# Attention: value products by row halves, and the heads' deviations inverted by a power on GpSimd

## The chip, the cores and the metric

The kernel runs on one core of a Trainium2 chip. The metric is the device time in microseconds (us) of one execution. Engines are named as in the profile: PE is TensorE (PEld its weight loads), DVE VectorE, ACT ScalarE, POOL GpSimd, SP SyncE.

## The reference

A model of two layers on 2048 tokens (32 sequences of 64) of 256 channels. The first layer is a recurrence over time and a feed-forward net with ternary weights; the second an attention stage and a routed feed-forward net. Only the attention is touched, and there only this:

```python
q = _ln(fp8_linear(ln_out, wq), qln_w, qln_b)        # 16 heads of 128
k = _ln(fp8_linear(ln_out, wk), kln_w, kln_b)        # 8 groups of 128
v = fp8_linear(ln_out, wv)
core = _gqa(q, k, v)                                 # softmax(q k / sqrt(128)) v, 64 x 64 scores per head
qx = _ln(fp8_linear(ln_out, wqx), qxln_w, qxln_b)
kx, vx = split(cond @ w_kv_x);  kx = _ln(kx, kxln_w, kxln_b)
xout = _gqa(qx, kx, vx)
catq = _div_clamp_fp8(concat([core, xout]), proj_smooth)
x = x + catq @ wproj * scale
```

`_ln` subtracts each head's mean (the kernel has done this in the weights) and divides by the root of the variance plus 1e-5. `_gqa` has two query heads to a group.

## The kernel before

One program of several stages after each other: the recurrence, the ternary net, the quantised layer norm, `attention_stage` for the self attention, the same function for the cross attention, and the routed net. In `attention_stage` a tile is 128 tokens (two sequences of 64, one in the partitions 0 to 63 and one in 64 to 127). A unit is two groups of one tile, that is four query heads (512 columns), two key heads and two value heads; a tile has four units (`UT`), a stage 64. Every engine runs its own list of steps, one unit a step, and in one step works on several units that are in different phases (`units(i, o, 0, 1, 2, ...)` are the unit of the step and those one, two, ... before it). The order within a step is the order of the code; engines wait for each other by counting semaphores (`wait_unit(..., u.before(k))` waits until unit u-k has passed).

A unit passes through: PE makes q (`q_bank`, L1401) and k, v (`kv_bank`; in the cross stage L1425); ACT squares q and k (L1353, L1355) and copies v; DVE sums the squares (L1245) and makes the variance (L1246); ACT takes Ln (L1368) and Exp with -0.5 (L1370), and DVE makes one Newton step in three small instructions (L1261, L1264, L1267), which gives `r6`; DVE scales q and k to `qn`, `kn` (L1291, L1296); PE transposes them (L1437, L1443), ACT takes them out as `qT`, `kT` (L1360, L1363); PE makes the scores (L1479), DVE their maxima (L1252), ACT four exponentials with their sums (L1384), DVE the reciprocals (L1327), POOL the product `pn` (L1213); PE transposes `pn` (L1464), ACT copies it into the block-diagonal `pT` in two halves of 64 partitions (L1375), whose other blocks stay zero from one memset; PE multiplies values and `pT` (L1485); DVE scales the result into bf16 `yb` (L1332), rounds it to fp8 in four dependent instructions (L1274, L1277, L1282, L1286), POOL makes `cat` from that (L1208), PE projects (L1455), and each fourth step DVE adds to `x_res` (L1312; in the cross stage also statistics, L1316).

```python
pT = sb("pT", [P, GU, HPG, 2, S])
if pv.live:
    pe.wait_ge(pT_ready, pv.count(2, 2))
    for g in range(GU):
        last = nc.tensor.matmul(po_ps[:, g * HPG * P:(g + 1) * HPG * P],
                                v_s[pv.o % 4][:, g * D:(g + 1) * D],
                                pT[:, g].rearrange("p h b s -> p (h b s)"), start=True, stop=True)
```

PE's step before: k and v of the unit one back, the transposes of qn and kn of the unit two back, the projection (five back), the transpose of pn (three back), q of the step's own unit, the scores (two back), the value products (three back). DVE's step m scales qn of unit m after the maxima of unit m-1, and the transpose of qn of unit m stands in PE's step m+2, while the scores of unit m-1 end PE's step m+1. On POOL there are also the conversions of the next tile (L1190, L1193, L1195), one step in four, and in the self stage the centring of the cross weights (L718, L720), in the other three.

## Time and profile before

| | us |
|---|---|
| median of 3 runs (1149.92 to 1151.87) | 1151.28 |
| the profiled execution | 1148.86 |
| its span in the trace | 1147.0 |
| PE busy (78% of the span) | 898.3 |
| DVE busy (79%) | 909.2 |
| ACT busy (65%) | 746.6 |
| POOL busy (34%) | 393.1 |

The self stage's units run from about 285 to 645, the cross stage's from about 668 to 1056. In the table of 40 slices PE is at nine tenths or more through both, with the TensorE clock fully granted. A reader takes from such a profile first the stretches with their busy engines, then one step of each engine in the timeline (start, length, what it waited for), since a stage of equal steps costs its period times their number. "x8" behind an operation is the number of records; a float32 matmul leaves two.

### The profile page before, as it was taken

How to read it: one execution, taken by the hardware profiler on the slowest of the kernel's cores; microseconds unless marked ns; L12 is line 12 of the kernel's file. 1: busy time of each engine (PE TensorE's matmuls, PEld its weight loads, DVE VectorE, ACT ScalarE, POOL GpSimd, SP SyncE). 2: the span in 40 equal slices, each digit the busy share in tenths (PEclk: the TensorE clock that was granted, in tenths of full speed). 3: DMA queues.
4: the chain of work that ended last, by engine and by line, in shares of the span. 5: the costliest groups of instructions: out<-in, count | busy, mean ns of one | idle time of the engine just before them, and what ended most of it. 6: DMA issues, size and time to landing. Idle time of an engine off the chain costs nothing. (4 is left out here: it accounts for less than half of the span.)

```text
span 1147.0 us, 22788 instructions
## 1 busy us (share of the span) xinstructions
PE 898.3 (78%) x6366; PEld 820.7 (72%) x6366; DVE 909.2 (79%) x2442; ACT 746.6 (65%) x2599; POOL 393.1 (34%) x500
## 2 busy tenths in 40 slices
PE   3720066621999999999999379999999999997738
PEld 3620033321899999999999269999999999996627
DVE  7989989877788888888888458888888888886461
ACT  3445034363888888888888457777777777775303
POOL 0008910000244444444443543333334333333024
PEclk9855569755999999999999789999999999999559
DMA  6021200001100000000000210000000000000400
GB/s 223 1 92 57 72 0 1 0 0 64 48 2 1 0 0 0 0 0 0 0 0 0 79 50 5 6 10 5 5 5 5 9 5 5 0 0 1 152 19 19
DMA packets 18265, 26.94 MB, mean 23 GB/s; under 512 B 1264, under 2 KB 15408, under 8 KB 17456
## 3 DMA queue, kind: packets, MB, share of 16 engines
q1 hardware_dynamic: 17840, 25.41, 6.5%
q0 software_dynamic: 384, 1.05, 0.3%
q8 instruction: 18, 0.29, 0.1%
q14 instruction: 23, 0.19, 0.1%
HBM read 23.83 MB, written 2.62 MB: 23 GB/s over the span
## 5 line engine op out<-in xcount | busy, mean ns | idle before, releaser
L1208 POOL TENSOR_TENSOR c_cat<-c_tb,c_mb 128x512 fp32r<-128x512 bf16 x64 | 74.7, 1167 | 228.9 <-DVE c_tb L1286 228.9
L1208 POOL TENSOR_TENSOR s_cat<-s_tb,s_mb 128x512 fp32r<-128x512 bf16 x64 | 74.3, 1161 | 178.6 <-DVE s_tb L1286 178.6
L1384 ACT ACTIVATE c_p<-c_kT_sc_ps,c_nmax 128x64 f32<-128x64 f32 x256 | 76.8, 312 | 79.4 <-DVE c_nmax L1252 79.4
L1384 ACT ACTIVATE s_p<-s_kT_sc_ps,s_nmax 128x64 f32<-128x64 f32 x256 | 76.8, 312 | 39.6 <-DVE s_nmax L1252 39.6
L1401 PE MATMUL s_q_ps<-wq,s_xqf 128*128 128x512 f32 x256 | 76.7, 422 | 32.9 <-POOL s_xqf L1190 32.9
L1401 PE MATMUL c_q_ps<-wq,c_xqf 128*128 128x512 f32 x256 | 76.8, 423 | 16.4 <-DVE wv L645 16.4
L1455 PE MATMUL s_pj_ps<-wp,s_cat 128*128 128x256 f32 x512 | 77.7, 294 | 2.9 <-POOL s_cat L1208 2.9
L1455 PE MATMUL c_pj_ps<-wp,c_cat 128*128 128x256 f32 x512 | 77.2, 293 | 2.9 <-POOL c_cat L1208 2.9
L1245 DVE TENSOR_REDUCE c_v<-c_sq 128x6 f32<-128x768 f32 x64 | 61.0, 953 | 16.2 <-ACT c_sq L1355 15.1
L1401 PEld LDWEIGHTS s_q_ps<-wq,s_xqf 128*128 128x128 f32 x256 | 44.3, 193 | 39.2 <-POOL s_xqf L1190 33.3
L1479 PEld LDWEIGHTS s_kT_sc_ps<-s_kT,s_qT 128*128 128x128 f32 x512 | 66.6, 191 | 7.4 <-ACT s_qT L1360 1.4
L1479 PEld LDWEIGHTS c_kT_sc_ps<-c_kT,c_qT 128*128 128x128 f32 x512 | 66.8, 191 | 6.7 <-issue 0.9
L1485 PE MATMUL c_po_ps<-c_pT,c_v 128*128 128x256 f32 x256 | 70.3, 397 | 0.9 <-ACT c_pT L1375 0.9
L1485 PE MATMUL s_po_ps<-s_pT,s_v 128*128 128x256 f32 x256 | 70.1, 397 | 0.9 <-ACT s_pT L1375 0.9
L1245 DVE TENSOR_REDUCE s_v<-s_sq 128x6 f32<-128x768 f32 x64 | 61.0, 953 | 9.5 <-ACT s_sq L1355 5.9
L1455 PEld LDWEIGHTS s_pj_ps<-wp,s_cat 128*128 128x128 f32 x512 | 65.3, 191 | 3.8 <-POOL s_cat L1208 3.6
L1455 PEld LDWEIGHTS c_pj_ps<-wp,c_cat 128*128 128x128 f32 x512 | 65.1, 191 | 3.8 <-POOL c_cat L1208 3.6
L1425 PE MATMUL c_kv_ps<-wk,c_ctxp 128*128 128x256 f32 x384 | 67.7, 312 | 0.0
L1479 PE MATMUL s_kT_sc_ps<-s_kT,s_qT 128*128 128x64 f32 x512 | 64.3, 268 | 0.8 <-ACT s_kT L1363 0.8
L1479 PE MATMUL c_kT_sc_ps<-c_kT,c_qT 128*128 128x64 f32 x512 | 64.2, 268 | 0.3 <-ACT c_kT L1363 0.2
L948 PE MATMUL tf_xT_ps<-identb,tf_xq 128*128 128x128 bf16 x32 | 5.1, 249 | 71.0 <-DVE tf_cur L853 71.0
L1401 PEld LDWEIGHTS c_q_ps<-wq,c_xqf 128*128 128x128 f32 x256 | 44.6, 195 | 22.6 <-DVE wv L645 16.6
(361 smaller groups left out, 2985.0 us busy)
## 6 DMA issues: line engine op xcount, KB each, us to landing
x_res<-in_x SPq DMA_DIRECT2D x4, 512.0 KB, 5.4
vT<-in_ctxT SPq DMA_DIRECT2D x2, 1024.0 KB, 9.9
tf_work<-in_wqT SPq DMA_DIRECT2D x2, 1024.0 KB, 6.2
tf_work<-in_wprojT SPq DMA_DIRECT2D x2, 1024.0 KB, 5.4
w_work<-in_wqxT SPq DMA_DIRECT2D x2, 1024.0 KB, 6.6
w_work<-in_wkvxT SPq DMA_DIRECT2D x2, 1024.0 KB, 8.1
c_ctx<-in_ctxT SPq DMA_DIRECT2D x16, 128.0 KB, 2.3
w_work<-in_wprojT SPq DMA_DIRECT2D x2, 1024.0 KB, 5.7
```

Source lines behind the costliest of these rows:

```text
L948: last = nc.tensor.transpose(xT_ps[:, h * P:(h + 1) * P], xq[par][:, h * P:(h + 1) * P], identb[:])
L1208: nc.gpsimd.tensor_tensor(cat[out8.o % 2][:], tb[:], mb[:], ALU.subtract).then_inc(cat_ready, 1)
L1245: norm(nc.vector.tensor_reduce(v6[:], sq[:].rearrange("p (h d) -> p h d", d=D), AX.X, ALU.add))
L1384: nc.scalar.activation(pe_s[:, a * S:(a + 1) * S], sc_ps[:, a * S:(a + 1) * S], ACT.Exp, bias=nmax[:, a:a + 1], accum_out=psum_s[:, a:a + ...
L1401: last = nc.tensor.matmul(out_ap, x_col(h), w_pair[part][:, h, c0:c1], start=(n == 0), stop=(n == 2 * KC - 1))
L1425: last = nc.tensor.matmul(kv[:, c:c + KW], ctx_p[tp][xp][:, h, :], w[wpart][:, h, cols], start=(n == 0), stop=(n == 3 * KC - 1))
L1455: last = nc.tensor.matmul(pj_ps[:, 0:C], cat[pj.o % 2][:, a * P:(a + 1) * P], wp[part][:, gpj * HU + a, :], start=(gpj == 0 and a == 0 and ...
L1479: last = nc.tensor.matmul(sc_ps[:, a * S:(a + 1) * S], qT[:, a * P:(a + 1) * P], kT[:, g * P + b * S:g * P + (b + 1) * S], start=True, sto ...
L1485: last = nc.tensor.matmul(po_ps[:, g * HPG * P:(g + 1) * HPG * P], v_s[pv.o % 4][:, g * D:(g + 1) * D], pT[:, g].rearrange("p h b s -> p ( ...
```

## The change

The value products no longer use a block-diagonal `pT`. Each matmul takes 64 rows (one sequence) of v and of the transposed pn, 128 columns (two heads), and writes one of two banks, one for each sequence; so four matmuls of 64 rows by 128 columns stand for two of 128 by 256. The two banks are the unit's q bank and a middle bank that holds the transposed pn (`qo_ps`, `out_banks`). Therefore the value products wait for qn of the unit two before PE's step, and q waits until `yb` of four units back is read. On PE they move from the end of the step to behind the k and v products of the next; the transposes of kn move behind the projection, q before the transpose of pn. `pT` is one copy by ACT (no memset). On ACT the Ln and Exp are gone, and the square of q stands behind the copy of pT instead of at the step's start. The power `v6 ** -0.5` is one POOL instruction at the head of POOL's step, and DVE's three Newton instructions are gone. On DVE `yb` comes before the reciprocals, and the last rounding instruction comes before the maxima. A constant in the recurrence (`K_BOUND`, 32.0 to 26.5) changes too, with no instruction added or removed.

```diff
-K_BOUND = 32.0
+K_BOUND = 26.5
-        pT = sb("pT", [P, GU, HPG, 2, S])
+        pT = sb("pT", [P, GU * P])
-        q_ps = [psum(f"q_ps{i}", [P, QW]) for i in range(2)]
+        qo_ps = psum("qo_ps", [P, 3, 512])
+        q_ps, po_ps = [qo_ps[:, 2 * i, :] for i in range(2)], qo_ps[:, 1, :]
+        def out_banks(u):
+            return qo_ps[:, u.o % 2:u.o % 2 + 2, 0:HU * S]
...
+                    if u.live:
+                        pool.wait_ge(var_ready, u.count(1, 1))
+                        wait_unit(pool, kn_ready, u.before(1))
+                        nc.gpsimd.tensor_tensor(r6[:], v6[:], minus_half[:], ALU.pow).then_inc(r_ready, 1)
...
-                        chain(nc.scalar.activation(l6[:], v6[:], ACT.Ln))
-                        wait_unit(act, r_ready, u.before(1))
-                        nc.scalar.activation(g6[:], l6[:], ACT.Exp, scale=-0.5).then_inc(rs_ready, 1)
-                        for b in range(2):
-                            rows = slice(b * S, (b + 1) * S)
-                            nc.scalar.activation(pT[rows, :, :, b, :], po_ps[rows, 0:GU * P].rearrange(
-                                "p (g h s) -> p g h s", g=GU, h=HPG), ACT.Copy).then_inc(pT_ready, 1)
+                        nc.scalar.activation(pT[:], po_ps[:, 0:GU * P], ACT.Copy).then_inc(pT_ready, 1)
...
+                    if pv.live:
+                        pe.wait_ge(pT_ready, pv.count(1, 1))
+                        pe.wait_ge(qn_ready, min(pv.n + 3, UNITS) if pv.static else pv.count(1, 3))
+                        for g in range(GU):
+                            for b in range(2):
+                                rows = slice(b * S, (b + 1) * S)
+                                last = nc.tensor.matmul(out_banks(pv)[:, b, g * P:(g + 1) * P],
+                                                        v_s[pv.o % 4][rows, g * D:(g + 1) * D],
+                                                        pT[rows, g * P:(g + 1) * P], start=True, stop=True)
+                        last.then_inc(pv_done, 1)
...
+                        wait_unit(pe, y_ready, u.before(4))
```

PE's order in a step of the self stage, before (s_po_ps holds the transposed pn, then the value products; s_kT_sc_ps the transposed kn, then the scores; REGISTER_ALU and ISA are counters of the sequencer):

```order
L1401 MATMUL s_q_ps<-wq,s_xqf 128x512 [waits s_qn_ready]
L1401 MATMUL s_q_ps<-wq,s_xqf 128x512 x3
L1479 MATMUL s_kT_sc_ps<-s_kT,s_qT 128x64 [waits s_kT_ready,s_qT_ready]
L1479 MATMUL s_kT_sc_ps<-s_kT,s_qT 128x64 x3
L1483 ISA
L1485 MATMUL s_po_ps<-s_pT,s_v 128x256 [waits s_pT_ready]
L1485 MATMUL s_po_ps<-s_pT,s_v 128x256
L1401 MATMUL s_kv_ps<-wk,s_xqf 128x256 [waits s_kn_ready]
L1401 MATMUL s_kv_ps<-wk,s_xqf 128x256 x3
L1401 MATMUL s_kv_ps<-wv,s_xqf 128x256 x4
L1431 REGISTER_ALU
L1437 MATMUL s_qT_ps<-ident,s_qn 128x2x64 [waits s_qT_ready,s_qn_ready]
```

and now (s_qo_ps is q, the transposed pn and the value products; what reads s_pT are the value products):

```order
L1386 MATMUL s_qo_ps<-wq,s_xqf 128x512 [waits s_y_ready,s_qn_ready]
L1386 MATMUL s_qo_ps<-wq,s_xqf 128x512 x3
L1468 MATMUL s_qo_ps<-ident,s_pn 128x128 [waits s_y_ready,s_pn_ready]
L1468 MATMUL s_qo_ps<-ident,s_pn 128x128
L1476 MATMUL s_kT_sc_ps<-s_kT,s_qT 128x64 [waits s_kT_ready,s_qT_ready]
L1476 MATMUL s_kT_sc_ps<-s_kT,s_qT 128x64 x3
L1386 MATMUL s_kv_ps<-wk,s_xqf 128x256 [waits s_kn_ready]
L1386 MATMUL s_kv_ps<-wk,s_xqf 128x256 x3
L1386 MATMUL s_kv_ps<-wv,s_xqf 128x256 x4
L1417 REGISTER_ALU [waits s_pT_ready]
L1421 MATMUL s_qo_ps<-s_pT,s_v 128x128 [waits s_qn_ready]
L1421 MATMUL s_qo_ps<-s_pT,s_v 128x128 x3
```

Before, the value products and the k and v products lay between the scores and the transposes of qn, which wait for qn. Now only the k and v products lie between the scores and the first instruction that waits for qn, the value products.

DVE's order in a step of the self stage, before:

```order
L1274 TENSOR_SCALAR s_yb<-s_yb 128x512 [waits s_y_ready]
L1261 SCALAR_TENSOR_TENSOR s_t<-s_g 128x6 [waits s_var_ready,s_rs_ready]
L1277 TENSOR_SCALAR s_eb<-s_yb 128x512 [waits s_cat_steps]
L1264 TENSOR_TENSOR s_t<-s_t,s_v 128x6 [waits s_norm_steps]
L1282 TENSOR_SCALAR s_mb<-s_eb 128x512 [waits s_cat_ready,s_cat_steps]
L1267 SCALAR_TENSOR_TENSOR s_r<-s_t,s_g 128x6 [waits s_norm_steps]
L1312 SCALAR_TENSOR_TENSOR x_res<-s_pj_ps,s_pscale,x_res 128x256 [waits s_pj_done]
L1252 TENSOR_REDUCE s_nmax<-s_kT_sc_ps 128x4 [waits s_exp_ready,s_sc_done]
L1286 TENSOR_TENSOR s_tb<-s_yb,s_mb 128x512 [waits s_cat_steps]
L1291 TENSOR_TENSOR s_qn<-s_q_ps,s_r 128x512 [waits s_t_done,s_r_ready]
L1296 TENSOR_TENSOR s_kn<-s_kv_ps,s_r 128x256 [waits s_v_ready]
L1327 RECIPROCAL s_rsum<-s_psums 128x4 [waits s_pn_ready,s_exp_ready]
```

and now:

```order
L1271 TENSOR_SCALAR s_yb<-s_yb 128x512 [waits s_y_ready]
L1274 TENSOR_SCALAR s_eb<-s_yb 128x512 [waits s_cat_steps]
L1279 TENSOR_SCALAR s_mb<-s_eb 128x512 [waits s_cat_ready,s_cat_steps]
L1307 SCALAR_TENSOR_TENSOR x_res<-s_pj_ps,s_pscale,x_res 128x256 [waits s_pj_done]
L1283 TENSOR_TENSOR s_tb<-s_yb,s_mb 128x512 [waits s_cat_steps]
L1262 TENSOR_REDUCE s_nmax<-s_kT_sc_ps 128x4 [waits s_exp_ready,s_sc_done]
L1288 TENSOR_TENSOR s_qn<-s_qo_ps,s_r 128x512 [waits s_t_done,s_r_ready]
L1293 TENSOR_TENSOR s_kn<-s_kv_ps,s_r 128x256 [waits s_v_ready]
L1323 TENSOR_TENSOR s_yb<-s_qo_ps,s_ism 128x512 [waits s_cadd_ready,s_pv_done]
L1330 RECIPROCAL s_rsum<-s_psums 128x4 [waits s_pn_ready,s_exp_ready]
```

The Newton rows L1261, L1264 and L1267 are gone, the addition to tb stands before the maxima s_nmax, so that qn follows the maxima at once, and yb stands before the reciprocals.

## Rows read from the trace of the kernel before

**Rows 1.** Stretches: us, busy of PE, PEld, DVE, ACT, POOL; PEclk, DMA, GB/s.
```profile
450.00:500.00 50.00, 50.00 (x368) 47.42 (x367) 42.74 (x133) 43.24 (x169) 21.36 (x34) 1.00 0.00 0
850.00:900.00 50.00, 50.00 (x377) 47.70 (x375) 41.00 (x122) 38.77 (x146) 18.13 (x24) 1.00 0.02 5
```

**Rows 2.** Timeline of PE, a self step: start us, us, instructions.
```profile
405.72 1.00 PE L1479 MATMUL s_kT_sc_ps<-s_kT,s_qT 128*128 128x64 f32 x8
406.55 1.08 PE L1485 MATMUL s_po_ps<-s_pT,s_v 128*128 128x256 f32 x4
407.29 0.82 PE L1401 MATMUL s_kv_ps<-wk,s_xqf 128*128 128x256 f32 x4
...
408.41 0.60 PE L1437 MATMUL s_qT_ps<-ident,s_qn 128*128 128x128 f32 x4
...
411.16 1.00 PE L1479 MATMUL s_kT_sc_ps<-s_kT,s_qT 128*128 128x64 f32 x8
```

**Rows 3.** Timeline of DVE, the same step.
```profile
406.85 0.42 DVE L1252 TENSOR_REDUCE s_nmax<-s_kT_sc_ps 128x4 f32<-128x256 f32 x1 [0.39 <-PE s_kT_sc_ps L1479]
407.19 0.41 DVE L1286 TENSOR_TENSOR s_tb<-s_yb,s_mb 128x512 bf16<-128x512 bf16 x1
407.52 0.69 DVE L1291 TENSOR_TENSOR s_qn<-s_q_ps,s_r 128x512 f32<-128x512 f32 x1
...
408.73 0.68 DVE L1332 TENSOR_TENSOR s_yb<-s_po_ps,s_ism 128x512 bf16<-128x512 f32 x1
409.46 0.95 DVE L1245 TENSOR_REDUCE s_v<-s_sq 128x6 f32<-128x768 f32 x1
...
410.53 0.28 DVE L1274 TENSOR_SCALAR s_yb<-s_yb 128x512 bf16<-128x512 bf16 x1
```

**Rows 4.** Timeline of PE, a cross step.
```profile
811.86 1.00 PE L1479 MATMUL c_kT_sc_ps<-c_kT,c_qT 128*128 128x64 f32 x8
...
813.42 1.05 PE L1425 MATMUL c_kv_ps<-wk,c_ctxp 128*128 128x256 f32 x6
...
815.02 0.60 PE L1437 MATMUL c_qT_ps<-ident,c_qn 128*128 128x128 f32 x4
...
817.76 1.00 PE L1479 MATMUL c_kT_sc_ps<-c_kT,c_qT 128*128 128x64 f32 x8
```

**Rows 5.** The value products of the self stage by line: min/median/max ns.
```profile
L1485 PE MATMUL s_po_ps<-s_pT,s_v x256: 379/379/634, 297.8 to 640.4; 128*128 128x256 f32 x128
```

**Rows 6.** Timeline at the start of the self stage: PE waits for DVE.
```profile
288.88 0.69 DVE L1291 TENSOR_TENSOR s_qn<-s_q_ps,s_r 128x512 f32<-128x512 f32 x1
...
289.63 0.42 PEld L1437 LDWEIGHTS s_qT_ps<-ident,s_qn 128*128 128x128 f32 x4 [0.95 <-DVE s_qn L1291]
```

**Rows 7.** Timeline around a 64-row matmul of the ternary stage.
```profile
211.13 0.93 PE L957 MATMUL tf_y_ps<-w2q,tf_hqT 128*128 128x256 bf16 x6 [0.73 <-ACT tf_hqT L904]
...
211.77 0.09 PEld L957 LDWEIGHTS tf_y_ps<-w2q,tf_hqT 64*128 64x128 bf16 x1 [0.21 <-issue]
211.99 0.11 PEld L930 LDWEIGHTS h_ps<-w1q,tf_xqT 128*128 128x128 bf16 x2
```

**Rows 8.** Groups of POOL instructions: busy us, mean ns, idle before.
```profile
L1208 POOL TENSOR_TENSOR s_cat<-s_tb,s_mb 128x512 fp32r<-128x512 bf16 x64 | 74.3, 1161 | 178.6 <-DVE s_tb L1286 178.6
...
L718 POOL TENSOR_TENSOR w_sums<-w_sums,s_minus_mean 128x1 f32 x36 | 6.8, 189 | 0.0
```

**Rows 9.** Timeline of POOL and DVE in a cross step with conversions.
```profile
816.58 0.73 POOL L1195 TENSOR_TENSOR c_ctxp<-c_ctx,c_ctxp 128x256 fp32r<-128x256 f32 x1
...
816.70 0.65 DVE L1246 TENSOR_SCALAR c_v<-c_v 128x6 f32<-128x6 f32 x1
```

**Rows 10.** DVE's variance scaling over the cross stage: min/median/max ns.
```profile
L1246 DVE TENSOR_SCALAR c_v<-c_v x64: 170/172/3354, 668.5 to 1041.1; 128x6 f32<-128x6 f32 x64
```

**Rows 11.** Timeline of DVE ahead of the maxima, every fourth cross step.
```profile
806.25 0.48 DVE L1312 SCALAR_TENSOR_TENSOR x_res<-c_pj_ps,c_pscale,x_res 128x256 f32 x1
806.88 0.43 DVE L1316 BATCH_NORM_STATS2 stat<-x_res  x1
```

More of the change, by code:

```diff
@@ L1241, in norm_guess @@
                     def norm_guess():
-                        norm.at(u.count(3))
+                        norm.at(u.count(1))
                         dve.wait_ge(sqq_ready, u.count(1, 1))
                         dve.wait_ge(sqk_ready, u.count(1, 1))
+                        wait_unit(dve, r_ready, u.before(1))
                         norm(nc.vector.tensor_reduce(v6[:], sq[:].rearrange("p (h d) -> p h d", d=D), AX.X, ALU.add))
@@ L1305, in step @@
                             round8(part)
-                        if u.live:
-                            newton(part)
                     if pj.live and pj.o % UT == UT - 1:
@@ L1344, in _ @@
                 act.wait_ge(prep.sem, own_consts)
-                act.wait_ge(cleared, 2)
-                chain = Chain(act, act_steps)
                 def step(i, o):
-                    u, sm, pv = units(i, o, 0, 1, 2)
+                    q, u, sm, pv = units(i, o, 0, 1, 2, 3)
                     if u.live:
-                        act.wait_ge(q_done, u.count(1, 1))
-                        wait_unit(act, var_ready, u.before(1))
-                        nc.scalar.activation(sq[:, 0:QW], q_bank(u)[:], ACT.Square).then_inc(sqq_ready, 1)
                         act.wait_ge(kv_done, u.count(1, 1))
@@ L1364, in step @@
                                              bias=col(f"k{pre}ln_b")).then_inc(kT_ready, 1)
[L1365 to L1370 removed]
                     if pv.live:
                         act.wait_ge(pt_done, pv.count(1, 1))
[L1373 to L1377 removed]
+                        nc.scalar.activation(pT[:], po_ps[:, 0:GU * P], ACT.Copy).then_inc(pT_ready, 1)
+                    if own_kv and q.live and o in CrossHead.WITH_UNITS:
                         cross_head_act(act, nc, aw, work, chunks, i, o)
+                    if q.live:
+                        act.wait_ge(q_done, q.count(1, 1))
+                        wait_unit(act, var_ready, q.before(1))
+                        nc.scalar.activation(sq[:, 0:QW], q_bank(q), ACT.Square).then_inc(sqq_ready, 1)
                     if sm.live:
@@ L1386, in step @@
                                                  ).then_inc(exp_ready, 1)
-                pipeline(act, step, ROUNDS, WIDTH, 2)
+                pipeline(act, step, ROUNDS, WIDTH, 3)
             @block.tensor
@@ L1406, in step @@
                 def step(i, o):
-                    u, kv_u, t, pv, pj = units(i, o, 0, 1, 2, 3, 5)
+                    u, kv_u, t, pt, pv, pj = units(i, o, 0, 1, 2, 3, 4, 5)
                     if kv_u.live:
@@ L1438, in step @@
                         last.then_inc(tq_done, 1)
-                        pe.wait_ge(kn_ready, t.count(1, 1))
-                        wait_unit(pe, kT_ready, t.before(1))
-                        wait_unit(pe, exp_ready, t.before(1, 4))
-                        for a in range(GU):
-                            last = nc.tensor.transpose(kT_ps[:, a * P:(a + 1) * P], kn[:, a * P:(a + 1) * P], ident[:])
-                        last.then_inc(t_done, 1)
                     if pj.live:
@@ L1459, in step @@
                         last.then_inc(pj_done, 1)
-                    if pv.live:
-                        pe.wait_ge(pn_ready, pv.count(1, 1))
-                        wait_unit(pe, y_ready, pv.before(1))
-                        for g in range(GU):
-                            last = nc.tensor.transpose(po_ps[:, g * P:(g + 1) * P], pn[:, g * P:(g + 1) * P], ident[:])
-                        last.then_inc(pt_done, 1)
+                    if t.live:
+                        pe.wait_ge(kn_ready, t.count(1, 1))
+                        wait_unit(pe, kT_ready, t.before(1))
+                        wait_unit(pe, exp_ready, t.before(1, 4))
+                        for a in range(GU):
+                            last = nc.tensor.transpose(kT_ps[:, a * P:(a + 1) * P], kn[:, a * P:(a + 1) * P], ident[:])
+                        last.then_inc(t_done, 1)
                     if u.live:
@@ L1470, in step @@
                         wait_unit(pe, qn_ready, u.before(2))
-                        split_product(q_bank(u)[:], lambda h: xqf[tp][:, h, :], wq, gp * QW, (gp + 1) * QW
+                        wait_unit(pe, y_ready, u.before(4))
+                        split_product(q_bank(u), lambda h: xqf[tp][:, h, :], wq, gp * QW, (gp + 1) * QW
                                       ).then_inc(q_done, 1)
+                    if pt.live:
+                        pe.wait_ge(pn_ready, pt.count(1, 1))
+                        wait_unit(pe, y_ready, pt.before(1))
+                        for g in range(GU):
+                            last = nc.tensor.transpose(po_ps[:, g * P:(g + 1) * P], pn[:, g * P:(g + 1) * P], ident[:])
+                        last.then_inc(pt_done, 1)
                     if t.live:
@@ L1481, in step @@
                         last.then_inc(sc_done, 1)
-                    if pv.live:
-                        pe.wait_ge(pT_ready, pv.count(2, 2))
-                        for g in range(GU):
-                            last = nc.tensor.matmul(po_ps[:, g * HPG * P:(g + 1) * HPG * P],
-                                                    v_s[pv.o % 4][:, g * D:(g + 1) * D],
-                                                    pT[:, g].rearrange("p h b s -> p (h b s)"), start=True, stop=True)
-                        last.then_inc(pv_done, 1)
                 pipeline(pe, step, ROUNDS, WIDTH, 5)
```

49 lines of the change are left out of this document (16 added, 33 removed).

## The prediction

> **What bounds the kernel now.** I read the table of slices first: both attention stages have PE at nine tenths or more, and nothing is changed outside them but a constant. Then the busy time by stretch [rows 1]: in 50 us PE is busy 50.00 in the self stage and in the cross stage, at the full clock, DVE 42.74 and 41.00, ACT 43.24 and 38.77, POOL 21.36 and 18.13. So a step lasts as long as PE's list. In the timeline of PE a self step lasts 411.16 - 405.72 = 5.44 us [rows 2], a cross step 817.76 - 811.86 = 5.90 [rows 4]; 64 units run in each stage, and I count 62 full steps, since two go into filling and draining.
>
> The reader is to see a second thing, since the change reorders engines: how much room DVE has in its answer to PE. It gets the scores, takes the maxima at 406.85 (it was waiting, 0.39 us), makes tb at 407.19, and qn from 407.52 to 408.21 [rows 3]; PE begins the transposes of that qn at 408.41 [rows 2]. Only 0.2 us were left, although PE had the value products and the k and v products to do in between.
>
> **The change, part by part.**
>
> Value products. One record now lasts 0.379 us [rows 5] and four of them 1.08 from first start to last end [rows 2]; the starts are (1.08 - 0.38) / 3 = 0.234 apart, so a step spends 4 x 0.234 = 0.93 on them (the k products' first record starts while the last is in flight). Afterwards there are eight records of half the columns, 0.117 each. One after the other they cost 8 x 0.117 = 0.94, which is nothing gained. If the two sequences' halves overlap entirely, 4 x 0.117 = 0.47. No row of this trace has two halves of the array at work, so these are the ends. I take 0.58, near the lower end: the halves share neither rows nor bank, which excludes what could keep them apart, but each matmul leaves two records for the same half, and in the order written only the second record of one meets the first of the next, which makes five slots of 0.117.
>
> TensorE: Matmul & The Clock Gate, Part 3 of the Trainium skill, has matmuls on different row groups start some nanoseconds apart and gives 3.07 times for four of them. No run here shows it yet. By that page full overlap would hold, and the sum below would come to about 14 us less.
>
> Going into and out of a 64-row shape. The ternary stage has one such matmul at the end of each five of 128 rows. The loads leave it 0.21 idle before it, and the next product starts 211.99 - 211.77 = 0.22 after it [rows 7]. Six matmuls start within 0.93 - 0.28 = 0.65, which is four intervals of 0.11 and one of 0.21. So each change of shape costs 0.10 to 0.11 over the usual interval. These are bf16; a float32 load is longer, so it may be twice that; zero is the other end. I take 0.10 in and 0.11 out.
>
> The new wait. The value products stand behind k and v and wait for qn. Counted from the start of the scores: the maxima start at 1.13 (405.72 to 406.85), qn follows directly, since tb has moved away, 0.34 later and lasts 0.69, so it ends at 2.16; PE's load starts 0.06 after qn (288.88 + 0.69 = 289.57 to 289.63 [rows 6]), at 2.22. PE itself has scores 0.83 and k and v 1.12 (406.55 - 405.72, 408.41 - 407.29 [rows 2]) and is there at 1.95. It waits about 0.27, which hides the way into the new shape. Behind the waiting instruction stands all of PE's step, and the next scores at its end, for which DVE's next maxima wait. That is a closed chain of one step: scores to maxima 1.13, maxima to end of qn 1.03, hand-over 0.06, value products 0.58, out of the shape 0.11, and from the transposes of qn to the next scores 411.16 - 408.41 = 2.75 (the same instructions, in another order) [rows 2, 3]. Sum 5.66 against 5.44: **0.22 longer in the self stage**, though PE has less to do.
>
> In the cross stage k and v last 815.02 - 813.42 = 1.60 [rows 4], so PE arrives at 0.83 + 1.60 = 2.43, behind qn at 2.22. There is no wait, and PE's list decides: 5.90 - 0.93 + 0.58 + 0.21 = 5.76, **0.14 shorter**.
>
> Ln, Exp, Newton and the copy of pT. They go from engines that PE does not wait for, and their cover stays the rest of the step; zero. The square of q comes later on ACT, but DVE reaches its reduction only after yb, later still; zero. The reciprocals come after yb, and pn is wanted a step later; zero.
>
> The power on POOL, 128 x 6 elements. Nothing like it is in the trace. The nearest below is a product of 128 x 1 at 0.189, the upper end a subtraction of 128 x 512 at 1.161 [rows 8]. Six elements are near the first, but a power is a computed function: I take 0.4. As a wait it is hidden: it starts with the variance and is wanted only behind four rounding instructions and the maxima. But it takes something from DVE. A scaling of six elements on DVE that usually takes 0.172 [rows 10] took 0.65 while POOL subtracted from 816.58 to 817.31: it ended at 817.35 [rows 9]. The power falls just on DVE's rounding instructions, of the same kind, so I add it to DVE's own chain. That chain, from the end of qn: hand-over 0.06, value products 0.58, their end seen 0.13 (406.72 to 406.85), yb 0.73, reduction and scaling 1.07 (409.46 to 410.53), four dependent rounding instructions of about 0.32 (0.28 and a hand-over, the last 0.41 long) 1.28, maxima 0.34, qn 0.69, and I allow 0.1 for the reciprocals: 4.98 [rows 2, 3]. Its room in a self step is 5.66 - 4.98 = 0.68. An ordinary step (two in four) absorbs the power; the step with the addition to x, 0.48 [rows 11], exceeds by 0.48 + 0.40 - 0.68 = 0.2; the step in which POOL also converts the next tile holds DVE's scaling up and exceeds by about 0.4: 0.15 a step. In the cross stage the addition brings 0.97 (806.25 to 807.22, with the statistics at 806.88 [rows 11]) and the conversions 0.73 and more [rows 9], against a room of 0.78: (0.5 + 0.3) / 4 = 0.2. **Steps of 5.81 and 5.96.**
>
> The sum: 62 x 0.37 + 62 x 0.06 = 26.7 us. The profiled execution of 1148.9 would become 1175.6; the median of the runs is 2.4 above it, so I predict **1178 us**.
>
> **The rivals.**
>
> 1. The halves do not overlap. This is also how the change would fail to do what it says. For it: each record of the scores, with only 64 columns, already takes about 0.10 ((1.00 for eight) [rows 2]), so short records are bound by their loads. Against: separate rows and banks. The steps are then 5.66 + 0.36 = 6.02 (DVE has room for the power) and 5.90 + 0.01 + 0.21 = 6.12: 62 x (0.58 + 0.22) = 50, **1201 us**.
>
> 2. The power is long. At 1.16 it lies on DVE's chain: 4.98 + 1.16 + 0.12 for the addition = 6.26 self, 6.38 cross, 62 x (0.82 + 0.48) = 81, **1232 us**. It decides from 0.7 on. For it: nothing excludes a slow computed function. Against: six elements only. SBUF — State Buffer, Who interferes with whom, in the Trainium skill calls the shared port of VectorE and GpSimd an exclusive lock for the whole instruction; by that page DVE pays all of the power at each meeting. Rows 9 agree (0.65 for 0.17).
>
> 3. Faster. The one mechanism is the value products at their lower bound, 0.47, with a free way out of the shape and DVE's loop with room for the power. The self chain is then 1.13 + 1.03 + 0.06 + 0.47 + 2.75 = 5.44, no loss, and the cross step 5.90 - 0.93 + 0.47 + 0.10 = 5.54: 62 x 0.36 = 22 gained, **1129 us**. It decides where self and cross steps together fall below 11.34. For it: PE has room for it in the cross stage; against: the chain over qn in the self stage allows no gain at all.
>
> 4. In between: self 0.15 longer, cross 0.15 shorter, **1151 us**.
>
> **How the numbers follow.** The forecast gets 0.46, rival 1 0.15, rival 2 0.12, rival 3 0.20, rival 4 0.07. The range of 1136 to 1222 leaves out rival 2 and part of rival 3. The forecast's own range, 0.47 to 0.58 for the products and 0.2 to 0.6 for the power, is 1160 to 1190. A measurement of this kernel can tell about 0.2% (2.3 us) from no change. Faster: 0.20 and 0.02 of rival 4 make 0.22; same 0.03; slower 0.46 + 0.15 + 0.12 + 0.02 = 0.75.
>
> **What would show it.** In the self stage PE should idle before the value products, released by DVE's qn, about 0.3 a step, and the period should be about 5.8; in the cross stage it should not idle, with a period of 5.9 to 6.0. The value products' eight records should start in pairs, and from first to the next group last 0.6 to 0.7. The power should last 0.2 to 0.6, with DVE's rounding instructions in its neighbourhood longer than 0.29. The forecast is wrong if the self period is at or below 5.44, if the value products last over 0.9, or if PE idles in the cross stage for DVE.

## The result and the profile after

The changed kernel takes 1165.21 us (median of 4 runs, 1161.86 to 1168.99) against 1150.95 (4 runs): a ratio of 1.0125, 95% interval 1.0092 to 1.0158. It is slower, as forecast and inside the range, but by 14.3 us where 26.7 were predicted. The profiled execution took 1164.44 us, 15.6 more than that of before.

From the first start of the scores in a stage to the last there are 63 steps. The two lines with their times, before and after (the self stage, then the cross stage; last two numbers before the ";": first and last start):

```profile
L1479 PE MATMUL s_kT_sc_ps<-s_kT,s_qT x512: 217/275/295, 291.7 to 634.6; 128*128 128x64 f32 x171
...
L1479 PE MATMUL c_kT_sc_ps<-c_kT,c_qT x512: 217/275/294, 677.1 to 1047.8; 128*128 128x64 f32 x171
```
```profile
L1476 PE MATMUL s_kT_sc_ps<-s_kT,s_qT x512: 221/275/294, 292.2 to 647.6; 128*128 128x64 f32 x171
...
L1476 PE MATMUL c_kT_sc_ps<-c_kT,c_qT x512: 221/275/422, 690.8 to 1064.4; 128*128 128x64 f32 x171
```

The self stage went from 342.9 to 355.4 us (5.44 to 5.64 a step), the cross stage from 370.7 to 373.6 (5.88 to 5.93). 12.5 + 2.9 = 15.4 is nearly all of the difference between the two profiles. The same sums for every kernel that was run:

| kernel | self step, us | cross step, us | median, us | ratio to before [95%] |
|---|---|---|---|---|
| before | 5.44 | 5.88 | 1150.95 | |
| after | 5.64 | 5.93 | 1165.21 | 1.0125 [1.0092, 1.0158] |
| e1: qn ahead of the maxima | 5.52 | 5.92 | 1156.86 | 1.0046 [1.0032, 1.0060] |
| e2: tb back behind the maxima | 6.01 | 6.00 | 1193.53 | 1.0385 [1.0356, 1.0414] |
| e3: POOL's conversions earlier | 5.64 | 5.84 | 1158.35 | 1.0077 [1.0053, 1.0102] |
| e4: Ln, Exp, Newton again | 5.78 | 6.06 | 1179.25 | 1.0263 [1.0231, 1.0295] |
| e5: products of 128 rows again | 5.93 | 6.11 | 1193.74 | 1.0376 [1.0359, 1.0393] |
| e6: before, with the power alone | 5.43 | 5.87 | 1148.51 | 0.9976 [0.9967, 0.9986] |
| e7: e1 and e3 together | 5.36 | 5.82 | 1140.54 | 0.9911 [0.9894, 0.9927] |
| e8: a second power | 5.80 | 6.06 | 1182.15 | 1.0275 [1.0257, 1.0292] |
| e9: a second power, 24 columns | 8.09 | 8.01 | 1449.22 | 1.26, a single run |

(Each ratio is to runs of before that were made beside that kernel; their medians were 1150.95 to 1151.22.)

A step in this table is an average over a stage, with the steps at its two ends in it. Taken one by one from the starts of the scores, the self steps are alike in the middle of the stage (before 5.44 to 5.46, after 5.64 to 5.68). The cross steps are not: the ordinary one fell from 5.91 to 5.83, 14 steps in which POOL also converts the next tile stand at 6.12, and the first and the last take 7.01 and 7.29 where they took 5.09 and 5.35. So the cross stage's +2.9 is made of about -5 from the shorter list of PE, +4 (14 x 0.29) from the conversion steps and near +4 from the two ends. At the first end PE had stood idle for 5.6 us before 687.7, and its granted clock was 0.50, the lower of its two levels (1.2 GHz), in every stretch of 2 us from 688 to 696; before, that was so from 674 to 676, with 0.72 in the stretch behind it and 1.00 from 678. In the last step PE waits 1.5 for qn, and the granted clock is 0.50 again from 1060 to 1062. Why the lower clock lasted longer at the first end was not tested.

In stretches of 50 us, to be held against [rows 1], PE was never idle before; now it is idle for 2.1 us in the self stage and for 0.5 in the cross stage. POOL is busy half as much again in the one and two thirds more in the other:

```profile
400.00:450.00 50.00, 47.92 (x391) 43.16 (x390) 41.62 (x100) 38.21 (x140) 32.41 (x42) 1.00 0.00 0
850.00:900.00 50.00, 49.54 (x408) 45.42 (x406) 39.75 (x98) 34.12 (x120) 29.89 (x32) 1.00 0.02 5
```

A self step on PE, to be held against [rows 2], in the timeline:

```profile
403.76 1.00 PE L1476 MATMUL s_kT_sc_ps<-s_kT,s_qT 128*128 128x64 f32 x8
...
405.98 0.71 PE L1421 MATMUL s_qo_ps<-s_pT,s_v 64*128 64x128 f32 x8 [0.22 <-DVE s_qn L1288]
406.62 0.66 PE L1432 MATMUL s_qT_ps<-ident,s_qn 128*128 128x128 f32 x4
...
409.43 1.00 PE L1476 MATMUL s_kT_sc_ps<-s_kT,s_qT 128*128 128x64 f32 x8
```

and the same step on DVE, against [rows 3]:

```profile
404.90 0.43 DVE L1262 TENSOR_REDUCE s_nmax<-s_kT_sc_ps 128x4 f32<-128x256 f32 x1
405.24 0.68 DVE L1288 TENSOR_TENSOR s_qn<-s_qo_ps,s_r 128x512 f32<-128x512 f32 x1
...
406.74 0.69 DVE L1323 TENSOR_TENSOR s_yb<-s_qo_ps,s_ism 128x512 bf16<-128x512 f32 x1 [0.49 <-PE s_qo_ps L1421]
...
408.79 0.43 DVE L1274 TENSOR_SCALAR s_eb<-s_yb 128x512 uint16<-128x512 uint16 x1
...
410.57 0.42 DVE L1262 TENSOR_REDUCE s_nmax<-s_kT_sc_ps 128x4 f32<-128x256 f32 x1 [0.56 <-PE s_kT_sc_ps L1476]
```

The closed chain can be read off: scores to maxima 1.14 (403.76 to 404.90), maxima to the end of qn 1.02 (405.92), 0.06 to the value products, 0.64 to the transposes of qn, 2.81 from there to the next scores: 5.67. PE stands idle for 0.22 behind qn, and at the end of the chain DVE stands idle for the scores (0.56). Each waits for the other once a step. (This step lasts 5.67; the median of the stage is 5.64.)

POOL around the same step; the power, of which [rows 8] could show nothing, is the fourth row:

```profile
407.74 0.61 POOL L1222 TENSOR_TENSOR s_pn<-s_p,s_rsum 128x256 f32<-128x256 f32 x1 [1.67 <-DVE s_rsum L1330]
408.31 0.19 POOL L718 TENSOR_TENSOR w_sums<-w_sums,s_minus_mean 128x1 f32 x1
408.67 0.40 POOL L720 TENSOR_TENSOR w_work<-w_work,w_sums  x1 [0.17 <-POOL w_sums L718]
409.03 1.38 POOL L1213 TENSOR_TENSOR s_r<-s_v,s_minus_half 128x6 f32<-128x6 f32 x1
```

It lasts 1.32 to 1.38 us for six columns, over three times the 0.4 of the prediction and above its upper bound of 1.16. DVE's eb, 0.29 before, is 0.43 long at 408.79; it began while POOL's centring of weights for the cross stage (L720, an addition, 408.67 to 409.07) was running, before the power. It ended at 409.22, 0.15 behind the centring.

In the cross stage the ordinary steps have no wait. The step in which POOL also converts the next tile lasts 6.11 here. From the timelines of POOL, DVE and PE there:

```profile
808.87 0.73 POOL L1200 TENSOR_TENSOR c_ctxp<-c_ctx,c_ctxp 128x256 fp32r<-128x256 f32 x1
809.56 1.37 POOL L1213 TENSOR_TENSOR c_r<-c_v,c_minus_half 128x6 f32<-128x6 f32 x1
```
```profile
808.97 0.78 DVE L1279 TENSOR_SCALAR c_mb<-c_eb 128x512 bf16<-128x512 bf16 x1
...
810.96 0.69 DVE L1288 TENSOR_TENSOR c_qn<-c_qo_ps,c_r 128x512 f32<-128x512 f32 x1 [0.37 <-POOL c_r L1213]
```
```profile
811.71 0.71 PE L1421 MATMUL c_qo_ps<-c_pT,c_v 64*128 64x128 f32 x8 [0.22 <-DVE c_qn L1288]
```

The variance was there at 808.34, but the power began at 809.56 behind three conversions; qn had to wait for it, and PE for qn. That path (power late in POOL's queue) is not in the prediction.

### The profile page after: what moved, and what is told of

Read it like the earlier page. It is cut to its first block and busy times, and to the rows that moved or that the text cites. A ratio compares the mean times of both kernels' runs of the same rounds, so it can differ in the third digit from the quotient of the medians.

```text
span 1162.7 us, 22980 instructions
## 1 busy us (share of the span) xinstructions
PE 891.0 (77%) x6878; PEld 787.2 (68%) x6878; DVE 899.9 (77%) x2058; ACT 687.9 (59%) x2215; POOL 560.8 (48%) x628
## 5 line engine op out<-in xcount | busy, mean ns | idle before, releaser
L1222 POOL TENSOR_TENSOR c_pn<-c_p,c_rsum 128x256 f32<-128x256 f32 x64 | 39.3, 614 | 130.4 <-DVE c_rsum L1330 130.4
L1386 PE MATMUL s_qo_ps<-wq,s_xqf 128*128 128x512 f32 x256 | 76.2, 420 | 32.6 <-POOL s_xqf L1195 32.5
L1222 POOL TENSOR_TENSOR s_pn<-s_p,s_rsum 128x256 f32<-128x256 f32 x64 | 39.3, 614 | 116.0 <-DVE s_rsum L1330 116.0
L1213 POOL TENSOR_TENSOR c_r<-c_v,c_minus_half 128x6 f32<-128x6 f32 x64 | 85.4, 1334 | 18.1 <-DVE c_v L1256 18.0
L1213 POOL TENSOR_TENSOR s_r<-s_v,s_minus_half 128x6 f32<-128x6 f32 x64 | 87.2, 1362 | 9.1 <-DVE s_v L1256 7.5
L1386 PE MATMUL c_qo_ps<-wq,c_xqf 128*128 128x512 f32 x256 | 77.0, 424 | 17.3 <-DVE wv L645 17.2
L1217 POOL TENSOR_TENSOR c_cat<-c_tb,c_mb 128x512 fp32r<-128x512 bf16 x64 | 74.2, 1160 | 16.6 <-DVE c_tb L1283 16.0
L1323 DVE TENSOR_TENSOR c_yb<-c_qo_ps,c_ism 128x512 bf16<-128x512 f32 x64 | 44.2, 691 | 39.6 <-PE c_qo_ps L1421 39.6
L1386 PEld LDWEIGHTS s_qo_ps<-wq,s_xqf 128*128 128x128 f32 x256 | 44.3, 193 | 38.8 <-POOL s_xqf L1195 32.9
L1323 DVE TENSOR_TENSOR s_yb<-s_qo_ps,s_ism 128x512 bf16<-128x512 f32 x64 | 44.2, 691 | 32.2 <-PE s_qo_ps L1421 32.2
L1350 ACT ACTIVATE c_qT<-c_qT_ps,c_lnp 128x512 f32<-128x512 f32 x64 | 49.9, 780 | 25.7 <-PE c_qT_ps L1432 25.7
```

What stands on the lines that cost most here:

```text
L1213: nc.gpsimd.tensor_tensor(r6[:], v6[:], minus_half[:], ALU.pow).then_inc(r_ready, 1)
L1217: nc.gpsimd.tensor_tensor(cat[out8.o % 2][:], tb[:], mb[:], ALU.subtract).then_inc(cat_ready, 1)
L1222: nc.gpsimd.tensor_tensor(pn[:].rearrange("p (a t) -> p a t", a=4), pe_s[:].rearrange("p (a t) -> p a t", a=4), rsum[:].unsqueeze(2).broad ...
L1323: nc.vector.tensor_tensor(yb[:].rearrange("p (h b s) -> p h b s", h=HU, b=2), out_banks(pv).rearrange("p b (h s) -> p h b s", h=HU), ism[: ...
L1350: nc.scalar.activation(qT[:], qT_ps[:], ACT.Identity, scale=lnp[:, 0:1], bias=lnp[:, 1:2]).then_inc(qT_ready, 1)
L1386: last = nc.tensor.matmul(out_ap, x_col(h), w_pair[part][:, h, c0:c1], start=(n == 0), stop=(n == 2 * KC - 1))
```

## The experiments

**e1 and e7: DVE makes qn before the maxima.** If the closed chain is what costs, it opens when qn no longer stands behind the scores.

```diff
                     if f8.live:
                         round8(3)
+                    if u.live:
+                        normalised()        # qn only
                     if sm.live:
                         maxima()
                     if u.live:
-                        normalised()
+                        normalised_k()      # kn
```

> DVE makes qn of the step's unit before the maxima of the unit before it (and kn after them); nothing else differs from the changed kernel. Chain theory (self step closed by scores, maxima, qn, value products): PE's 0.22 us wait for qn goes, and the self step falls from 5.65 to PE's own list, 5.38 to 5.45, partly held up by the power, which now stands on the way (yb, reduction, power, qn, products, some 5.2 in ordinary steps and 5.6 where POOL converts): 13 to 17 us less, 1148 to 1153. Rival, the power is what lengthens the self step: qn can't come earlier than the power allows, no gain, 1163 to 1168. Rival, PE's list itself is longer: no gain either. Cross steps unchanged in all.

1156.86 us, outside the 1148 to 1153 that the chain theory wanted: 8.4 us gained, the self step down from 5.64 to 5.52, about half of what was expected. PE's wait for qn, 0.22 or more in nearly every step before, is 0.10 to 0.18 in a third of the steps and less in the others, but DVE now waits for ACT, since the exponentials start later. The timeline of DVE of e1:

```profile
405.55 0.18 DVE L1333 RECIPROCAL s_rsum<-s_psums 128x4 f32<-128x4 f32 x1 [0.18 <-ACT s_p L1372]
405.88 0.95 DVE L1255 TENSOR_REDUCE s_v<-s_sq 128x6 f32<-128x768 f32 x1 [0.15 <-ACT s_sq L1348]
...
406.95 0.50 DVE L1271 TENSOR_SCALAR s_yb<-s_yb 128x512 bf16<-128x512 bf16 x1
```

and POOL beside it:

```profile
406.88 0.42 POOL L720 TENSOR_TENSOR w_work<-w_work,w_sums  x1 [0.17 <-POOL w_sums L718]
407.26 1.38 POOL L1213 TENSOR_TENSOR s_r<-s_v,s_minus_half 128x6 f32<-128x6 f32 x1
```

The rounding instruction that usually takes 0.29 took 0.50, again beside POOL's centring. So it reads as a second chain, now through DVE itself, with 0.2 of blocking by POOL's side work in about half of the steps. e7 below is the test of that.

**e3: on POOL the conversions and the centring stand before the product `pn`, not after it**, so that they fill the time in which POOL waits for the reciprocals, and the power finds the queue empty.

```diff
                         ... cat[out8.o % 2][:], tb[:], mb[:], ALU.subtract).then_inc(cat_ready, 1)
-                    if soft.live:
-                        ... pn
                     if u.live and o % UT == 0:
                         ... convert(nxt, par, ...)
                     if own_kv and u.live and o in CrossHead.WITH_UNITS:
                         cross_head_pool(pool, nc, aw, work, minus_mean[:], i, o)
+                    if soft.live:
+                        ... pn
```

> Only the conversions and the centring on POOL go before pn. Chain theory: the cross steps with conversions fall from 6.11 to 5.83, 16 times 0.28 = 4.5 us less; the self step stays at 5.65, its chain doesn't touch POOL: 1159 to 1162. Rival, the power lengthens the self step: it starts 0.47 sooner after the variance there, and the self step falls too, 10 us or more less in all.

1158.35 us. The self stage is the same (5.64), the cross stage 6.0 us shorter (5.84 a step). Step by step, the conversion steps fell from 6.12 to 5.83 like all others, 4.0 us in 14 of them, near the 4.5 expected; the rest is mostly the first step, 4.74 for 7.01, with a granted clock of 0.50 from 686 to 688, 0.86 in the next 2 us and 1.00 from 690. So the loss in the conversion steps came through what POOL does around them (the power's late start and the blocking of DVE, which this edit removes together), and in the self stage the closed chain over qn hides whatever is gained beside it.

**e7: both.**

> qn before the maxima, and on POOL the conversions and the centring go before the product pn, into the time in which POOL waits. Chain theory: the gain of qn first, and in the cross stage the conversion steps fall from 6.11 to 5.83 (16 times 0.28, 4.5 us), and the power follows the variance at once in all steps: 1142 to 1148, faster than both kernels. If the power or PE's list decided, at most the 4.5 us come: 1160.

1140.54 us, faster than the kernel before by 0.9%, and 24.7 less than the changed kernel, where e1 gave 8.4 and e3 6.9. The excess over their sum is in the self stage: e3 alone changes nothing there, on top of e1 it takes the step from 5.52 to 5.36. That is the second chain of e1, with POOL's blocking gone from it. PE is busy without a gap again (stretch 400 to 450, columns as in [rows 1]):

```profile
400.00:450.00 50.00, 50.00 (x415) 45.63 (x416) 42.12 (x105) 39.16 (x147) 34.89 (x47) 1.00 0.00 0
```

PE's self step in the timeline of e7, without any wait, 404.85 to 410.21 = 5.36:

```profile
404.85 1.00 PE L1479 MATMUL s_kT_sc_ps<-s_kT,s_qT 128*128 128x64 f32 x8
...
406.78 0.72 PE L1424 MATMUL s_qo_ps<-s_pT,s_v 64*128 64x128 f32 x8
407.42 0.66 PE L1435 MATMUL s_qT_ps<-ident,s_qn 128*128 128x128 f32 x4
...
410.21 1.00 PE L1479 MATMUL s_kT_sc_ps<-s_kT,s_qT 128*128 128x64 f32 x8
```

**e2: tb goes back behind the maxima**, ahead of qn, where it stood in the kernel before. It is a dose for the closed chain: 0.33 us more in it, and less ahead of the maxima.

```diff
-                    if f8.live:
-                        round8(3)
                     if sm.live:
                         maxima()
+                    if f8.live:
+                        round8(3)
```

> The last rounding instruction goes back between the maxima and qn on DVE, 0.33 us. Chain theory: all 0.33 is added to each self step (5.65 to 5.98, 21 us), and the cross step, whose qn is wanted at 2.52 after the scores and then comes at 2.55, gains little: 1185 to 1190. Rivals (power, or PE's list): no change, 1165, since DVE has the same work in all.

1193.53 us, a little more than expected. The self step grew by 0.37 for 0.33 put in, and PE's wait before the products went from 0.22 to 0.55:

```profile
406.00 0.72 PE L1421 MATMUL s_qo_ps<-s_pT,s_v 64*128 64x128 f32 x8 [0.55 <-DVE s_qn L1288]
```

What is put into this chain comes out in full. Together with e1 and e7 this settles the mechanism of the loss in the self stage.

**e5: the value products as before** (block-diagonal `pT`, two matmuls of 128 rows and 256 columns with four records, and ACT's copy in two halves again), all else as changed.

```diff
-                        for g in range(GU):
-                            for b in range(2):
-                                ... matmul(out_banks(pv)[:, b, ...], v_s[...][rows, ...], pT[rows, ...])
+                        for g in range(GU):
+                            ... matmul(q_bank(pv)[:, ...], v_s[...][:, ...], pT[:, g])   # 128 x 256
```

> The changed kernel's order with the value products as before (block-diagonal pT, 128 rows, 256 columns, into the q bank). If the halves overlap as the trace reads, the products take 0.93 in place of 0.65 and no change of shape: self 5.65 + 0.28 = 5.93, cross 5.91 + 0.93 - 0.74 = 6.10: 30 us more, 1190 to 1198. If the halves gained nothing (only the order mattered): 1165.

1193.74 us, self step 5.93. In its timeline the products, with the transposes behind them, start 0.97 apart, where the halves take 0.64:

```profile
404.68 1.13 PE L1424 MATMUL s_qo_ps<-s_pT,s_v 128*128 128x256 f32 x4 [0.22 <-DVE s_qn L1289]
405.65 0.60 PE L1435 MATMUL s_qT_ps<-ident,s_qn 128*128 128x128 f32 x4
```

So the halves do overlap (rival 1 is out), and inside the changed order they are worth 28.5 us; the new order without them costs 42.7 us over the kernel before. They are worth that much only at this place: the old products took 0.73 from their first start to the next group's in the old order, and take 0.97 here behind the wait (0.88 in cross steps without one).

**e6: the kernel before with the power alone** in place of Ln, Exp and Newton; order and products as before.

```diff
+                        nc.gpsimd.tensor_tensor(r6[:], v6[:], minus_half[:], ALU.pow).then_inc(r_ready, 1)
...
-                        if u.live:
-                            newton(part)
...
-                        chain(nc.scalar.activation(l6[:], v6[:], ACT.Ln))
-                        nc.scalar.activation(g6[:], l6[:], ACT.Exp, scale=-0.5).then_inc(rs_ready, 1)
```

> The kernel before with the power on POOL in place of Ln, Exp and Newton, and nothing else. There the way from the variance to r took 1.29 us (405.18 to 406.47) and ended 0.4 before the maxima; the power takes 1.32 to 1.38. Chain theory: PE's list stays the bound, 1150 to 1153. Rival, the power costs DVE or POOL time that counts: 1157 or more.

1148.51 us, 0.24% faster. The power is no cost at all to the old kernel. The rounding instructions keep their usual length (groups of DVE over 300 to 630 us; before, then e6; mean ns behind the "|"):

```profile
L1282 DVE TENSOR_SCALAR s_mb<-s_eb 128x512 bf16<-128x512 bf16 x61 | 17.9, 294 | 0.0
L1277 DVE TENSOR_SCALAR s_eb<-s_yb 128x512 uint16<-128x512 uint16 x61 | 17.6, 288 | 0.0
```
```profile
L1269 DVE TENSOR_SCALAR s_eb<-s_yb 128x512 uint16<-128x512 uint16 x61 | 18.0, 294 | 2.1
L1274 DVE TENSOR_SCALAR s_mb<-s_eb 128x512 bf16<-128x512 bf16 x61 | 17.9, 294 | 2.1
```

That they do lie beside it is seen in the timelines; in that of e7, POOL's power and two of DVE's rounding instructions:

```profile
404.21 1.33 POOL L1213 TENSOR_TENSOR s_r<-s_v,s_minus_half 128x6 f32<-128x6 f32 x1 [0.41 <-DVE s_v L1256]
```
```profile
404.36 0.29 DVE L1274 TENSOR_SCALAR s_eb<-s_yb 128x512 uint16<-128x512 uint16 x1
404.69 0.29 DVE L1279 TENSOR_SCALAR s_mb<-s_eb 128x512 bf16<-128x512 bf16 x1
```

In the traces of e6 and e7, 244 of these instructions each lie wholly within a power, and all last 293 to 298 ns.

**e4: the changed kernel with Ln, Exp and Newton again** (Ln and Exp between ACT's kT and pT), order and halves as changed.

```diff
-                        nc.gpsimd.tensor_tensor(r6[:], v6[:], minus_half[:], ALU.pow).then_inc(r_ready, 1)
...
                         if f8.live:
                             round8(part)
+                        if u.live:
+                            newton(part)
...
+                        chain(nc.scalar.activation(l6[:], v6[:], ACT.Ln))
+                        nc.scalar.activation(g6[:], l6[:], ACT.Exp, scale=-0.5).then_inc(rs_ready, 1)
```

> The changed kernel with Ln, Exp and Newton as before in place of the power. Chain theory: the self step stays at 5.65, the cross steps with conversions lose their 0.28: 1160 to 1166. Rival, the power is what made the kernel slower: back to about 1151.

1179.25 us: neither theory had it (1160 to 1166, or 1151). In the new order ACT takes kT out later, Ln stands behind that, and DVE waits for Exp's result with its rounding instructions queued behind the first Newton instruction. DVE's timeline of e4:

```profile
399.52 0.28 DVE L1282 TENSOR_SCALAR s_yb<-s_yb 128x512 bf16<-128x512 bf16 x1
400.47 0.17 DVE L1269 SCALAR_TENSOR_TENSOR s_t<-s_g 128x6 f32<-128x6 f32 x1 [0.67 <-ACT s_g L1374]
```

That wait stood in the old kernel too, but shorter; the first row is from the waits of before, the second from those of e4 (total us, times, longest):

```profile
DVE s_t L1261 <- ACT s_g L1370: 19.3, 61, 0.3
```
```profile
DVE s_t L1269 <- ACT s_g L1374: 33.0, 60, 0.7
```

On average that is 0.55 for 0.32. So in the new order the slow power is the better way by 14 us. I placed Ln where the old code had it; another place on ACT was not tried.

**e8 and e9: a second power**, on constants and into a tile nobody reads, directly behind the first; in e8 of 6 columns, in e9 of 24.

```diff
                         nc.gpsimd.tensor_tensor(r6[:], v6[:], minus_half[:], ALU.pow).then_inc(r_ready, 1)
+                        wait_unit(pool, d_ready, u.before(1))
+                        nc.gpsimd.tensor_tensor(d6[:], c6[:], minus_half[:], ALU.pow).then_inc(d_ready, 1)
```

> The changed kernel with a second power of 128 x 6 on GpSimd right behind the first, on constants and into a tile that nobody reads (added work; nothing is left out). It doubles what the power takes of GpSimd, and of whatever GpSimd takes from VectorE, without delaying the reciprocals themselves. If the power lies on VectorE's chain, as the prediction put it, another 1.3 us of it goes on top in nearly every step, 62 x 2 x about 1: over 1270 us. If it only costs through GpSimd's queue, the ordinary self steps stay at 5.64 (GpSimd has 4.9 of work in 5.6 then) and only the steps with conversions grow, by up to 1.3 in one of four: 1165 + 0 to 2 x 16 x 1.3 = 1168 to 1205 us, likeliest 1185. VectorE's rounding instructions tell directly: under the first theory those beside the second power last over 0.6, under the other at most 0.45.

> As e8, but the second power is of 128 x 24 instead of 128 x 6. It measures whether the 1.32 us are a price of the instruction or of its elements. Fixed price: the second power lasts about 1.4 us and the time is that of e8. Price by the element (0.22 us each): it lasts 5.3 us, GpSimd has about 9 us of work in a step, and the kernel takes over 1500 us. Half and half: about 3 us, 1300 us. I take the price by the element as likelier (0.6), since a plain product of 128 x 1 takes 0.19 us in all.

e8: 1182.15 us, near the 1185 of the queue theory and far from 1270. In the cross stage it came as that theory had it: the steps with conversions grew from 6.12 to 6.77, all others stayed at 5.83. In the self stage it did not: the average step grew from 5.64 to 5.80. DVE's rounding instructions are no longer than in the changed kernel (after, then e8, 300 to 630 us):

```profile
L1274 DVE TENSOR_SCALAR s_eb<-s_yb 128x512 uint16<-128x512 uint16 x59 | 22.1, 374 | 2.0
```
```profile
L1279 DVE TENSOR_SCALAR s_eb<-s_yb 128x512 uint16<-128x512 uint16 x57 | 21.4, 376 | 2.0
```

(The 374 and 376 for the usual 294 are the meetings with POOL's centring.) This is weaker than I had expected of it: in the trace of e8 no rounding instruction lies beside any of the 128 second powers; the maxima, qn and kn do, at their usual 0.42, 0.68 and 0.42. What e8 shows is that the second power costs through the queue. The way was another than I wrote: `cat` stands behind the powers, ends at 410.45 in the timeline of e8, and PE's projection waits for it, starting 0.73 behind the transposes instead of 0.41 (415.80 to 416.21 in the next step):

```profile
409.29 1.16 POOL L1222 TENSOR_TENSOR s_cat<-s_tb,s_mb 128x512 fp32r<-128x512 bf16 x1
```
```profile
409.77 0.66 PE L1437 MATMUL s_qT_ps<-ident,s_qn 128*128 128x128 f32 x4
410.50 1.23 PE L1449 MATMUL s_pj_ps<-wp,s_cat 128*128 128x256 f32 x8
```

e9: 1449.22 us in its only run, between my cases of 1300 and over 1500. The lines of the second power, e8 and e9, min/median/max ns:

```profile
L1218 POOL TENSOR_TENSOR s_d<-s_c,s_minus_half x64: 1313/1317/1397, 289.8 to 651.3; 128x6 f32<-128x6 f32 x64
```
```profile
L1219 POOL TENSOR_TENSOR s_d<-s_c,s_h x64: 4154/4158/4227, 289.2 to 792.3; 128x24 f32<-128x24 f32 x64
```

If the price is a fixed part and one for each column, which two widths can't test, it is (4158 - 1317) / 18 = 158 ns a column and 1317 - 6 x 158 = 370 ns for the instruction.

## Why the prediction was right and wrong

**The new wait and the closed chain: right.** Predicted 5.66 for the self step without the power's share, with PE idle 0.27 for qn; the step shown lasts 5.67 with 0.22 idle, and the average is 5.64. Two errors of 0.05 cancel, which is luck: products and way out take 0.64 and not 0.69, from the transposes to the scores it is 2.81 and not 2.75. e2 (dose) and e7 (removal) show the mechanism, not only the sum. e1 shows one thing that the prediction lacked: with this chain open, the next one, DVE's own list with POOL's blocking in it, lies only 0.12 below it.

**Value products and shape change: overlap right, model wrong.** The forecast had five slots of 0.117 and 0.10 in and 0.11 out, 0.79 together. The records of e7's products start in four pairs at 0, 0.21, 0.33 and 0.44, the members of a pair 6 to 7 ns apart, and the transposes follow 0.20 to 0.21 after the last pair. The intervals between pairs are 0.11 except the first, doubled. So the overlap is complete, four slots of 0.11, with about 0.10 into the shape and 0.09 out of it, as the ternary stage's bf16 matmul had shown [rows 7]: 0.64. Whether the way in is hidden by the wait for qn, as the prediction has it, stays open: in the changed kernel the first interval is 0.21 after a wait too, but in e5, where no shape changes, the first interval is also 0.10 longer after a wait (0.32 against 0.22 for the later ones, and 0.23 without a wait). The start of a pair's members, some nanoseconds apart, is what Part 3 of TensorE: Matmul & The Clock Gate in the Trainium skill says; the trace agrees, with 6 to 7 ns.

**What the old products took: mis-sized.** From the spacing of their records I put 4 x 0.234 = 0.93 on PE. In the old step the k products start 0.73 behind them (406.55 to 407.29 in [rows 2]): the four records start at 0, 0.27, 0.49 and 0.70, and the next group 0.03 later. Taking 0.73 out and 0.64 in makes the wait-free self step 5.36 for 5.44, 0.08 less, where 0.14 was forecast for the cross step. The ordinary cross step is 5.83 and not 5.76. I had noticed that the next records began while the last product was in flight and did not draw the consequence: a term must be measured from the start of its group to the start of the next, or as the change of a whole step.

**The power: the term that failed.** The step of the prediction is "so I add it to DVE's own chain", with 0.4 us, worth 0.15 a self step and 0.2 a cross step, 62 x 0.35 = 21.7 us of the 26.7. Its size was wrong in one direction (1.32 to 1.38, above the bound), its effect in the other: DVE's rounding instructions run beside the power at full pace (e6 and e7, 293 to 298 ns for each of them). In the self stage I find no cost of it: the step is 5.64 where the chain without the power had been worked out as 5.66, and the steps with the addition and with the conversions, which were to exceed by 0.2 and 0.4, are within 0.05 of the others. In the cross stage an ordinary step has no cost of it either (5.83, as in e7), and the step with conversions has 0.29 more (0.06 on average over the stage), which e3 takes away by moving the conversions: it was the power's late start in POOL's queue, and the conversions' own blocking of DVE. I had argued by analogy from a scaling that was held up by POOL's subtraction [rows 9]. That row was right about the subtraction and says nothing of a power.

With the power at zero the prediction's own numbers give 62 x (0.22 - 0.14) = 5 us, too little. The 15.6 between the two profiles are about that, plus 3.7 (62 x 0.06) for the mis-sized products, plus 4.0 for the cross steps with conversions, plus near 4 for the longer first and last cross step, less 1 for the self step's 5.64 in place of 5.66. The prediction had nothing for the late power and the two ends, and a cost of 21.7 us for blocking by the power that is not there. That the result lay within 13 us of the forecast is in part luck: one error made up for others.

**The signs that were named.** The products' eight records start in pairs and take 0.64 to the next group, as said. PE idles for qn in the self stage, 0.22 for the 0.3 said, but the period is 5.64 and not 5.8. The power lasts 1.32 to 1.38 and not 0.2 to 0.6. The rounding instructions that are longer than 0.29 are those beside POOL's other work. And one sign of the forecast being wrong did come: PE idles in the cross stage for DVE, by 0.22 to 0.24 in nearly every step with conversions.

**Rival 1 is out** by the pairs and by e5. **Rival 4** (self 0.15 longer, cross 0.15 shorter, 1151) had the self stage nearly (0.20), the cross stage not (0.05 longer on average).

**Rival 2: refuted in its price.** It said that a power above 0.7 decides and that 1.16 gives 1232 us. The power is longer than that, and the kernel takes 1165. By the exclusive lock in the section Who interferes with whom of SBUF — State Buffer in the Trainium skill, which was cited there, DVE would pay all of it at each meeting; for POOL's casts, its subtraction and its centring the traces agree (0.78 for 0.29 at 808.97; in the changed kernel the 46 rounding instructions that met the centring ended 0.15 behind it, whether they had begun 0.03 or 0.29 behind its start), for the power they do not. That section ties the block to DVE's access to the port as well, but the same rounding instructions were held up by the centring and not by the power. So the difference lies in what GpSimd's instruction does; what it is, no run here tells.

**Rival 3: out for the change as written.** "The chain over qn in the self stage allows no gain at all" held. With qn ahead of the maxima and POOL's side work moved, a gain comes out: 1140.54 us, about half of what the rival had. PE has no wait in e7, and its steps are 0.08 shorter in either stage, which is what 0.64 in place of 0.73 for the value products gives; e7's order with the old products was not run.

**"Ln, Exp and Newton removed: zero"** is near for the old order (e6: 2.6 us gained against the runs of before made beside it), not for the new one, where they would cost 14 us at the place where e4 has them.

## What to carry to other kernels

When an instruction of the busiest engine is moved behind a wait, sum the closed chain that this makes over one step; if it is longer than the engine's list, reorder the engine that answers (here one swap on VectorE), since anything saved elsewhere stays hidden until then. When a slow instruction goes to a side engine, what counts is what stands ahead of it and behind it in that engine's queue, not its share of busy time. Do not carry the blocking seen with one kind of GpSimd instruction over to another: find in a trace the neighbours that run beside that instruction, and compare their lengths with the usual. An experiment that adds the instruction again tells nothing of this if no such neighbour falls beside the added one.

## What the runs showed of the hardware that was not expected

- A power of 128 x n float32 on GpSimd took 1.32 us for 6 columns and 4.16 for 24 (by a straight line through these two, 0.37 us and 0.158 us a column), while a product of 128 x 256 in the same list takes 0.61.
- VectorE's bf16 rounding instructions (0.29) keep their length beside such a power (293 to 298 ns, 244 of them in e7), but took 0.37 to 0.52 when they began beside the centring, an addition on GpSimd, and 0.66 to 0.78 beside the subtraction of the conversions; the scaling of six elements took up to 0.78 in place of 0.17 beside a cast. The blocked ones end at a fixed distance behind GpSimd's instruction: 0.15 us for the rounding ones, 0.02 to 0.03 for the scaling (changed kernel, both stages).
- Eight float32 records on two halves of 64 rows start within 0.44 us, in pairs 6 to 7 ns apart.
- At the start of the cross stage, after 5.6 us without work, TensorE's granted clock was 0.50 from 688 to 696, and the first step took 7.01; in e3, after 4.7 us without work, it was 0.50 from 686 to 688 and 1.00 from 690, and the first step took 4.74.
